# Slots of a group of batches in one row of narrow tiles, with one copy a group, and new orders on every engine

## The diff under test

The slots of a whole group are made in one visit: all batches of the group write side by side into one PSUM bank, and the group's sums, now in tiles of 32 columns as well, follow directly in the same bank. ScalarE copies slots and sums of a group out at once. The values (V2s) get a ring of six and the turned weights (prT) a ring of four, laid over the experts' turned activations, whose clearing now waits for the last slots. The lists of all engines are in a new order; of these the diff is cut to pieces.

```diff
+def slots_done(b):
+
+    return 0 if b < 0 else next(g for g, (first, end) in enumerate(POST) if first <= b < end) + 1
...
+RV = 6
...
-        prT = sb("prT", P, 2, 2, HS)
-        V2s = sb("V2s", P, 2, 2, P)
-        pvr = sb("pvr", P, NB, EG * S)
+        V2s = sb("V2s", P, RV, 2, P)
+        pvr = sb("pvr", P, 2, F)
...
-        act = pvr[:, :, :].rearrange("p n m -> p (n m)").rearrange("p (k f) -> p k f", k=2)
+        act = pvr[:, :, :]
         actT = sb("actT", P, NG, FC, ET * Q)
+
+        prT = actT[:, :, :, :].rearrange("p g (c j) m -> p (g c) j m", j=2)
...
             def clear_actT():
+                pool.wait_ge(pv_ok, len(POST))
...
-            scale_features(13); rstd2(12); apply2(12); scale_features(14); rstd2(13); apply2(13); scale_features(15)
-            out_bias(8); add_bias(15); rstd2(14); apply2(14); rest1(1); out_bias(9); rstd2(15); clear_hT()
-            out_bias(10); out_bias(11); out_bias(12); slot_rstd(0); slot_rstd(1); clear_actT(); out_bias(13)
-            out_bias(14); out_bias(15); spread_keys(1); pack_keys(0)
-            spread_keys(2); spread_keys(3); pack_keys(1); scale2(0); pack_values(0); scale2(1); pack_values(1)
...
+            apply2(12); scale_features(14); add_bias(14); add_bias(15); rstd2(13); apply2(13); scale_features(15)
+            rstd2(14); apply2(14); rstd2(15); out_bias(6); rest1(0); rest1(1); out_bias(7); out_bias(8); out_bias(9)
+            out_bias(10); out_bias(11); out_bias(12); out_bias(13); out_bias(14); slot_rstd(0); slot_rstd(1)
+            clear_hT(); clear_actT(); out_bias(15); spread_keys(1); pack_keys(0); spread_keys(2); spread_keys(3)
+            pack_keys(1); scale2(0); pack_values(0); pack_values(1); pack_values(2); scale2(1); pack_values(3)
...
             def keep_slot_values(b):
                 wait(sc, v2p_ok, b + 1)
-                wait(sc, pv_ok, b - 1)
-                sc.activation(V2s[:, b % 2], ps[:, 2, 0:2 * P].rearrange("p (j d) -> p j d", j=2),
+                wait(sc, pv_ok, slots_done(b - RV))
+                sc.activation(V2s[:, b % RV], ps[:, 2, 0:2 * P].rearrange("p (j d) -> p j d", j=2),
                               ACT.Copy).then_inc(v2_ok, 1)
...
-            def keep_slots(b):
-                wait(sc, pv_ok, b + 1)
-                sc.activation(pvr[:, b, :], ps[:, 7, 0:EG * S], ACT.Copy).then_inc(pvr_ok, 1)
+            def keep_slots(g):
+                first, end = POST[g]
+                wait(sc, pv_ok, g + 1)
+                wait(sc, pvs_ok, g - 1)
+                wait(sc, ao_ok, g - 1)
+                sc.activation(pvr[:, g % 2, 0:(end - first) * 5 * S], ps[:, 7, 0:(end - first) * 5 * S],
+                              ACT.Copy).then_inc(pvr_ok, 1)
 
             def keep_prT(b):
                 wait(sc, tp_ok, b + 1)
-                wait(sc, pv_ok, b - 1)
-                sc.activation(prT[:, b % 2], ps[:, 5, :].rearrange("p (j m) -> p j m", j=2),
+                wait(sc, pv_ok, slots_done(b - 4))
+                sc.activation(prT[:, b % 4], ps[:, 5, :].rearrange("p (j m) -> p j m", j=2),
...
-                wait(ve, rzp_ok, g)
+                wait(ve, pv_ok, g)
...
-                    ve.wait_ge(pv_ok, NB)
+                    ve.wait_ge(pv_ok, len(POST))
                 else:
-                    wait(ve, pvr_ok, end)
+                    wait(ve, pvr_ok, g + 1)
                 wait(ve, pvs_ok, g)
 
-                outputs = ps[:, 7, 0:EG * S].unsqueeze(1) if end == NB else pvr[:, first:end, :]
+                outputs = (ps[:, 7, 0:EG * S] if end == NB else pvr[:, g % 2, 0:n * EG * S]).rearrange(
+                    "p (n m) -> p n m", m=EG * S)
...
-                ve.wait_ge(rzp_ok, g + 1)
+                if end == NB:
+                    ve.wait_ge(rzp_ok, 1)
+                else:
+                    ve.wait_ge(pvr_ok, g + 1)
                 ve.wait_ge(pvs_ok, g + 1)
+                of_sums = ps[:, 5, 0:S] if end == NB else pvr[:, g % 2, n * EG * S:n * 5 * S]
                 ve.tensor_tensor(aoT[:, :, first:end].rearrange("p s n -> p n s"),
-                                 ps[:, 5 if end == NB else 7, P:P + n * S].rearrange("p (n s) -> p n s", s=S), pvs[:, 0:n, :],
+                                 of_sums.rearrange("p (n s) -> p n s", s=S), pvs[:, 0:n, :],
...
-            def slot_sums(g):
-                first, end = POST[g]
-                n = end - first
-                wait(pe, rsel_ok, g + 1)
-                if end == NB:
-                    wait(pe, prT_ok, NB)
-                else:
-                    wait(pe, pvr_ok, turned["pv"])
-                wait(pe, ao_ok, g)
-                turned["sums"] += end < NB
-                for hf in range(2):
-                    last = pe.matmul(ps[hf * 64:hf * 64 + 64, 5 if end == NB else 7, P:P + n * S], heads64[:, :], rsel[:, hf, 0:n * S],
-                                     start=True, stop=True)
-                last.then_inc(rzp_ok, 1)
-
...
-            def slots(b):
-                k = b % 2
-                wait(pe, prT_ok, b + 1)
-                wait(pe, v2_ok, b + 1)
-                wait(pe, pvr_ok, b)
-                wait(pe, ao_ok, turned["sums"])
-                turned["pv"] += 1
-                for j in range(2):
-                    for r in range(EG):
-                        last = pe.matmul(ps[r * Q:(r + 1) * Q, 7, 0:EG * S], V2s[:, k, j, r * Q:(r + 1) * Q],
-                                         prT[:, k, j, r * EG * S:(r + 1) * EG * S], start=(j == 0), stop=(j == 1))
-                last.then_inc(pv_ok, 1)
+            def slots(g):
+                first, end = POST[g]
+                n = end - first
+                wait(pe, prT_ok, end)
+                wait(pe, v2_ok, end)
+                wait(pe, pvr_ok, g)
+                for b in range(first, end):
+                    at_b = slice((b - first) * EG * S, (b - first + 1) * EG * S)
+                    for j in range(2):
+                        for r in range(EG):
+                            last = pe.matmul(ps[r * Q:(r + 1) * Q, 7, at_b], V2s[:, b % RV, j, r * Q:(r + 1) * Q],
+                                             prT[:, b % 4, j, r * EG * S:(r + 1) * EG * S], start=(j == 0), stop=(j == 1))
+                if end == NB:
+                    last.then_inc(pv_ok, 1)
+                wait(pe, rsel_ok, g + 1)
+                sums_at = ps[:, 5, 0:S] if end == NB else ps[:, 7, n * EG * S:n * 5 * S]
+                for hf in range(2):
+                    for half in range(2):
+                        tile = slice((2 * hf + half) * Q, (2 * hf + half + 1) * Q)
+                        last = pe.matmul(sums_at[tile], heads64[:, half * Q:(half + 1) * Q], rsel[:, hf, 0:n * S],
+                                         start=True, stop=True)
+                last.then_inc(rzp_ok if end == NB else pv_ok, 1)
...
-            project(5); turn_xn(6); attention_out(3); key_sums(4); slots(0); turn_pr(1); key_values(4); slot_values(2)
-            scores(2); turn_qz(4); project(6); turn_xn2(3); attention_out(4); key_sums(5); slots(1); turn_xn(7)
-            key_values(5); turn_pr(2); slot_values(3); scores(3); turn_qz(5); project(7); turn_xn2(4); key_sums(6)
...
+            attention_out(5); turn_xn(8); scores(4); key_values(6); slot_values(4); project(8); turn_qz(6); slots(0)
+            turn_xn2(5); attention_out(6); turn_pr(4); key_sums(7); scores(5); key_values(7); turn_xn(9)
...
-            turn_pr(15); slot_sums(3); slots(15); slot_sums(4); queries(2); slot_projection(0)
...
+            slot_values(14); turn_xn2(15); turn_pr(14); scores(15); slot_values(15); slots(3); turn_pr(15); queries(0)
+            queries(1); slots(4); queries(2); queries(3); slot_projection(0); slot_projection(1); warm3()
...
-            slot_values_out(1); scores2(0); scores2(1); key_weights(0); scores2(2); scores2(3)
-            key_weights(1); scores2(4); turn_at(0); scores2(5); value_weights(0); scores2(6); turn_at(1); outputs2(0)
-            scores2(7); value_weights(1); turn_at(2); scores2(8); turn_at(3); outputs2(1); turn_at(4); outputs2(2)
-            scores2(9); turn_at(5); scores2(10); value_weights(2); turn_at(6); scores2(11); turn_at(7); outputs2(3)
-            turn_at(8); scores2(12); scores2(13); outputs2(4); turn_at(9); outputs2(5); turn_at(10); scores2(14)
...
+            slot_keys(0); slot_keys(1); slot_values_out(0); slot_values_out(1); scores2(0); scores2(1); key_weights(0)
+            scores2(2); scores2(3); key_weights(1); scores2(4); turn_at(0); value_weights(0); scores2(5); scores2(6)
+            value_weights(1); outputs2(0); turn_at(1); value_weights(2); scores2(7); scores2(8); value_weights(3)
+            outputs2(1); turn_at(2); scores2(9); scores2(10); turn_at(3); turn_at(4); outputs2(2); turn_at(5)
+            outputs2(3); scores2(11); scores2(12); turn_at(6); turn_at(7); outputs2(4); scores2(13); outputs2(5)
```

(141 more changed lines are left out.)

76 lines of the change are left out of this document (19 added, 57 removed).

## The computation

```python
def _mha(q, k, v, Wq, bq, Wk, bk, Wv, bv, Wo, bo):
    ...
    scores = jnp.einsum('bqhd,bkhd->bhqk', qh, kh) / jnp.asarray(np.sqrt(dh), q.dtype)
    attn = jax.nn.softmax(scores, axis=-1)
    out = jnp.einsum('bhqk,bkhd->bqhd', attn, vh).reshape(Bq, Lq, Dm)
    return out @ Wo + bo
...
x = x + attention(layernorm(x))              # linear attention with a feature map
x2 = layernorm(x)
o = slot_query + _mha(slot_query, x2, x2, d_...)   # 16 slots gather from 256 rows
h = layernorm(o) * e_ln_g + e_ln_b
o = o + (silu(h @ W1 + b1) * silu(h @ Wg + bg)) @ W2 + b2   # one expert a slot
x = x + _mha(x2, o, o, c_...)                # the rows gather from the slots
```

## The kernel as it stood

| What | Before |
| --- | --- |
| Median of 3 runs | 181.52 us (180.36 to 181.67) |
| The profiled execution's own time | 181.89 us |
| Span of its profile | 180.2 us |
| TensorE matmul busy | 168.9 us (94%), 1508 passes |
| TensorE weight loads busy | 130.0 us (72%) |
| GpSimd busy | 133.2 us (74%) |
| VectorE busy | 129.7 us (72%) |
| ScalarE busy | 112.7 us (63%), 289 instructions |
| Chain that ended last, by engine | PE 82%, POOL 7%, DVE 4%, issue 2%, ACT 2% |
| Granted TensorE clock | full throughout |

### One profiled run, no edit

How to read it: one execution, slowest core, us unless ns; L and a number is a source line. 1 busy time by engine, 2 the same in 40 slices (tenths; PEclk the granted TensorE clock), 3 DMA queues, 4 the chain that set the end, 5 groups by cost and what they waited for, 6 DMA issues and landing times.

```text
span 180.2 us, 4766 instructions
## 1 busy us (share of the span) xinstructions
PE 168.9 (94%) x1508; PEld 130.0 (72%) x1508; DVE 129.7 (72%) x385; ACT 112.7 (63%) x289; POOL 133.2 (74%) x271
## 2 busy tenths in 40 slices
PE   6889999999999999999999989889989999999991
PEld 5737778577876787778678866534855889899990
DVE  3868998658785896577957676544439999996821
ACT  2245476886788877678576767514216868767760
POOL 3788997899989978889974992360028686979961
PEclk9999999999999999999999999999999999999999
DMA  4808995999999000000000000000000000001233
GB/s 134 238 24 285 380 313 150 391 315 384 314 379 253 19 0 5 2 4 2 0 0 4 0 5 0 2 4 0 4 0 0 4 0 33 29 29 64 89 123 117
DMA packets 20188, 18.45 MB, mean 102 GB/s; under 512 B 1305, under 2 KB 15970, under 8 KB 20162
## 3 DMA queue, kind: packets, MB, share of 16 engines
q1 hardware_dynamic: 19298, 17.47, 30.9%
q10 hardware_dynamic: 864, 0.66, 1.2%
HBM read 16.03 MB, written 2.10 MB: 101 GB/s over the span
## 4 chain that ended last, share of the span: by engine, by line
PE 82%; POOL 7%; DVE 4%; issue 2%; ACT 2%; DVEq 0%; POOLq 0%
PE ps L1218 15%; PE ps L1455 8%; PE ps L1515 7%; PE ps L1293 6%; PE ps L1274 4%; PE ps L1487 4%; PE ps L1251 4%; PE ps L1228 4%; PE ps L1331 3%; PE ps L1241 3%; PE ps L1478 2%; PE ps L1320 2%; PE ps L1264 2%; PE ps L1285 2%; PE ps L1424 2%
## 5 line engine op out<-in xcount | busy, mean ns | idle before, releaser
L1218 PE MATMUL ps<-Wproj,xnT 128*128 128x512 f32 x64 | 29.9, 593 | 0.0
L506 POOL TENSOR_TENSOR Wgs<-Wgs,W2s 128x256 f32<-128x256 f32 x30 | 17.9, 622 | 5.7 <-DVE W2s L1059 5.7
L589 ACT ACTIVATE pr<-ps,nmax 128x256 f32<-128x256 f32 x32 | 14.9, 472 | 5.0 <-DVE nmax L945 4.7
L1218 PEld LDWEIGHTS ps<-Wproj,xnT 128*128 128x128 f32 x64 | 11.0, 191 | 8.2 <-issue 8.1
L1293 PE MATMUL ps<-XN2T,Ad 128*128 128x256 f32 x64 | 16.7, 383 | 0.1
L906 DVE TENSOR_REDUCE ss<-sq 128x64 f32<-128x512 f32 x16 | 10.9, 679 | 7.8 <-ACT sq L596 7.8
L1515 PE MATMUL ps<-W1s,W2s 128*128 128x128 f32 x120 | 15.2, 275 | 0.0
L452 POOL TENSOR_SCALAR xn<-X,nm,rs 128x127 f32<-128x127 f32 x30 | 13.9, 471 | 1.5
L1515 PEld LDWEIGHTS ps<-W1s,W2s 128*128 128x128 f32 x120 | 14.5, 192 | 0.2
L418 POOL TENSOR_SCALAR xn<-X,nm,rs 128x127 f32<-128x127 f32 x30 | 13.6, 464 | 0.5 <-POOL sel L376 0.2
L426 POOL TENSOR_TENSOR qz<-ft,rz 128x256 f32<-128x256 f32 x16 | 10.2, 637 | 4.6 <-DVE rz L895 4.6
(11 more groups left out here) (212 smaller groups left out, 484.9 us busy)
## 6 DMA issues: line engine op xcount, KB each, us to landing
W1s<-in_L_ffn_e_W_dram SPq DMA_DIRECT2D x4, 1024.0 KB, 8.2
Wgs<-in_L_ffn_e_Wg_dram SPq DMA_DIRECT2D x4, 1024.0 KB, 8.8
W2s<-in_L_ffn_e_W_dram SPq DMA_DIRECT2D x16, 256.0 KB, 8.5
out_dram<-W2s SPq DMA_DIRECT2D x15, 128.0 KB, 1.7
X<-in_L_attn_x_dram SPq DMA_DIRECT2D x3, 512.0 KB, 7.1
X<-in_L_attn_x_dram ACTq DMA_DIRECT2D x2, 128.0 KB, 2.4
X<-in_L_attn_x_dram ACTq DMA_DIRECT2D x1, 256.0 KB, 3.4
slotr<-in_L_ffn_slot_query_dram SPq DMA_DIRECT2D x8, 16.0 KB, 2.7
```

Source lines behind the costliest of these rows:

```text
L506: last = pool.tensor_tensor(heads(at[:, k, j * HS:(j + 1) * HS], S), heads(ep[:, k, j * HS:(j + 1) * HS], S), over(rsm[:, k, j * H:(j + 1) ...
L589: last = sc.activation(pr[:, k, hf, :], ps[:, 4, hf * NT:(hf + 1) * NT], ACT.Exp, bias=nmax[:, k, hf:hf + 1], accum_out=psm[:, b, hf:hf + 1])
L1218: last = pe.matmul(banks(b)[:, j, :], xnT[:, k, j * P:(j + 1) * P], Wproj[:, :], start=True, stop=True)
```

## Measured

Slower: a run takes 2.2% more time than it did.

| What | Before | After |
| --- | --- | --- |
| Median time | 181.07 us (180.36 to 181.67) | 185.54 us (185.07 to 189.41) |
| Ratio after to before | | 1.022, 95% interval 1.0175 to 1.0266 |
| Span of the profile | 180.2 us | 187.7 us |
| Granted TensorE clock, mean over the span | full | 0.967 |
| TensorE passes, ScalarE instructions | 1508, 289 | 1528, 278 |

The change made the kernel 4.5 us slower. The profile of after is of its slowest execution (189.41 us, a slow run, its span 4.2 to 4.6 us longer than that of the three others), so the medians say how much the change costs, and what this profile alone shows is not read as an effect of the change.

A forecast was written before the change was run, and what follows sets the result against it. The prediction took TensorE to bound the streaming part and GpSimd's chain the stretch from about 97 to 107 us. It summed 181.5 - 3.2 - 2.0 + 0.5 = 176.8 us, range 173.8 to 179.9.

The forecast's parts named there:

- A visit to the narrow tiles costs 0.29 us, and eleven visits saved where TensorE binds give 3.2 us: Streaming part: switching tile shape costs 0.14 us on entering, 0.15 on leaving; eleven fewer visits where TensorE binds save 3.2 us.
- Taking additions and a rest1 out of GpSimd's chain ahead of the last rstd gives 2 us: About 97 to 107 us: moving three additions and one rest1, 3.3 us on GpSimd, gains 2 us.
- The displaced work goes to time that GpSimd has free, so it costs nothing: Behind the last rstd2: GpSimd's 8.8 us queue about matches its 6.3 us idle and 2.3 us of additions there before.
- The slower way that was named: GpSimd paces the stream, its queue delays slots' rstd, early value weights wait for copies: 183.5 us; slower by over 1%, 0.08.
- Half a microsecond for new waits in the last part: Last part: TensorE's work is the same in another order, with 0.5 us allowed for new waits.

## Afterwards

### Why the prediction was wrong

The forecast was 176.8 us, 4.7 us faster; the kernel took 185.5, 4.5 us slower. The main cause is a wait that the forecast had no place for. The new list of GpSimd puts eleven instructions without a pause behind the last batch's rstd (the factor that its rows are scaled by), exactly when VectorE scales that batch from SBUF to SBUF (apply_last), and VectorE waits for them: 6.27 us for two instructions that took 1.02 before. TensorE has nothing else to do, stands 6.2 us, and comes back at half its clock. With only GpSimd's run held back until VectorE was done, the two took 0.59 us and the kernel 181.6; with eight of the additions moved to a later idle place, 1.76 us and 180.0; and the kernel before, with a run of six instructions there and nothing else of the change, had 3.66 us and took 184.4.

Step by step:

- *A visit to the narrow tiles costs 0.29 us, and eleven visits saved where TensorE binds give 3.2 us.* Price and effect held. A group of four takes 1.29 us (64 passes 1.03, sums 0.11, 0.15 lost by what follows) where it took 2.46, which is four visits of 0.29. From the sixth projection to the last the chain needs 56.7 us in place of 60.0. The lists moved, so nine of the saved visits lie in that stretch and not eleven: 2.6 of its 3.3 us. Of the rest, 0.4 us is a pause of TensorE at 33.2 us that the profile of before has and that of after has not. The Trainium skill, in "TensorEngine Tiling (Array Packing)", section "Key Properties", says that changing the tiling mode drains TensorE. The trace agrees: the first product behind a visit takes 0.15 to 0.19 us longer than elsewhere.
- *Taking additions and a rest1 out of GpSimd's chain ahead of the last rstd gives 2 us.* Nearly: from the last projection to apply_last the chain shortened from 15.1 to 13.6 us, so 1.5.
- *The displaced work goes to time that GpSimd has free, so it costs nothing.* This is the step that failed. It was sized by GpSimd's own idle time, and in that it was right: the run was done by 113.6 us, and even with the run held back, so that it ended at 113.0, GpSimd then waited 2.0 us for the slots' statistics. But GpSimd's idle time was free only as long as VectorE had no SBUF work beside it. The Trainium skill bears on this in "SBUF — State Buffer", section "Who interferes with whom": VectorE has a pair of SBUF ports that it shares with GpSimd under an exclusive lock, and a copy or a tensor_scalar can contend for it. The runs agree: three columns copied beside three additions took 1.51 us from SBUF and 0.16 from PSUM, with the same numbers and the same additions.
- *No price for TensorE's clock.* Behind the pause the clock was 0.57 of full from 112 to 118 us, and from the end of apply_last to the slots' rstd 9.6 us passed, against 7.9 where a pause of 1.7 us at the same place had left the clock full. So the wait cost about 1.7 us more than its length. A second fall of the clock, in the experts' first products (48 passes in 7.05 us, against 5.36 at the full clock), is not charged to it: it stands as well in the profile with GpSimd's run held back, where apply_last took 0.59 us. What brings it stays open.
- *The slower way that was named* (GpSimd paces the stream, its queue delays the slots' rstd, 183.5 us) was the right engine in the wrong place: it did not pace the stream, and the slots' rstd did not wait for GpSimd. What the run held up was VectorE.
- *The opening was not priced.* The sixth projection began 3.5 us later in the profile of after. Of this, 1.6 us lie ahead of the third projection (0.5 to 1.1 in four other profiles with the new order); 0.9 from the third to the fifth, where the copy caught behind three additions costs 1.3 us (0.6 in two other profiles); and 1.0 from the fifth to the sixth, where the new order does eight more passes of the first attention's output product (0.9 us). With that copy reading PSUM and nothing else changed the kernel took 186.0 us, in a spread of 184.6 to 187.0, so no run shows what it is worth by itself.
- *Half a microsecond for new waits in the last part.* From the first scores2 to the end the chain took 46.1 us in the profile of after, 44.8 in that with the copy from PSUM and 45.5 before, so nothing of the loss is shown to lie there.

With GpSimd held back for apply_last, its additions moved behind the slots' rstd and the copy read from PSUM, the kernel took 179.4 us, 1.0% under before (ratio 0.9895, 0.9862 to 0.9927). That is what the change is worth here, not the 4.7 us forecast. In that profile the sixth projection still began 1.6 us later than before, and the clock still fell in the experts' products. Four of its runs had a full mean clock and took 178.9 us in the mean, four had 0.988 or 0.989 and took 179.6, so that fall makes an estimated 0.6 us in the runs that have it; how the rest of the missing 2.6 us divides was not separated.

### What to carry to other kernels

When work is moved into an engine's idle time, look at what the neighbours do in that time: a run of GpSimd instructions without a pause is no free filler beside a VectorE instruction that reads and writes SBUF and on which TensorE waits. Read the mean duration of the same instruction in both profiles; one that grows with an unchanged shape (1.02 to 6.27 us for the pair) and shows no releaser points to a wait inside the instruction. Here it was mended by order (the run later, or behind a wait), and for a small copy by taking the source from PSUM. A run that is only held back can meet the next VectorE instructions: a tensor_tensor with two SBUF inputs then took 2.35 us in place of 0.26. And the pause of TensorE was charged twice here, by its 6.2 us and by about 1.7 us of lower clock behind it.

### What the runs showed of the hardware that I had not expected

VectorE did not get its turn at the first end of a GpSimd instruction. The second instruction of apply_last began at 105.89 us, beside a rest1 that ended near 107, and its record ended only at 111.59 us, 0.1 us behind the fifth addition of the run and past the ends of six instructions ahead of that one; with the copy's source changed, the same tail gave the same 6.27 us. With the run cut to three instructions it ended 0.1 us behind the first rest1 (1.76 us for the pair), and in the kernel before behind one addition (1.02 us). The section of the Trainium skill cited above, "Who interferes with whom" in "SBUF — State Buffer", says that whoever issues first has the shared pair for the whole instruction, and the other blocks. These rows show waits that outlast several instructions. GpSimd's records overlap by 0.04 us within a run (0.72 us long, 0.68 apart), so the next instruction has begun, by the records, when one ends; what lets VectorE in at one end and not at another was not tried and stays open.
